# A state-space phase with its B and C rows brought to GpSimd by DMA instead of by TensorE and ScalarE

**Profiler page.** One profiled execution on the slowest core, in us unless ns is written; L12 is line 12 of the kernel. 1 busy time (PEld: TensorE's weight loads), 2 busy tenths in 40 slices (PEclk: granted clock), 3 DMA queues, 4 the chain that ended last, 5 costly groups with the idle time before them and its releaser, 6 DMA issues. The chain is left out here.

```text
span 5612.1 us, 115070 instructions
## 1 busy us (share of the span) xinstructions
PE 5032.5 (90%) x35572; PEld 2620.9 (47%) x35572; DVE 4228.8 (75%) x7371; ACT 3587.7 (64%) x6073; POOL 3942.2 (70%) x3460
## 2 busy tenths in 40 slices
PE   6777699999999999999999999999999966777798
PEld 2323255555555555555555555555555522332243
DVE  5777577877787778777878787878787835777666
ACT  5666467677766776777667766776677645666333
POOL 5777677777777777777777777777777715877400
PEclk8999899999999999999999999999999978999899
DMA  0000233334333443334333443334333300000000
GB/s 25 1 1 0 64 97 98 96 99 111 99 96 95 109 105 96 95 98 112 101 95 97 109 106 95 97 97 114 99 97 97 99 18 11 1 1 0 19 6 9
DMA packets 288616, 401.74 MB, mean 72 GB/s; under 512 B 99673, under 2 KB 107341, under 8 KB 288021
## 3 DMA queue, kind: packets, MB, share of 16 engines
q1 hardware_dynamic: 288468, 400.27, 28.3%
HBM read 24.72 MB, written 2.10 MB: 5 GB/s over the span
## 5 line engine op out<-in xcount | busy, mean ns | idle before, releaser
L1436 POOL TENSOR_TENSOR at_qn<-at_t,at_rn 128x512 f32<-128x512 f32 x768 | 961.4, 1273 | 575.9 <-ACT at_rn L1171 410.4
L1179 ACT ACTIVATE at_pr<-at_sc 128x384 f32<-128x384 f32 x768 | 396.3, 516 | 660.7 <-DVE at_sc L1306 660.2
L1302 DVE TENSOR_REDUCE at_mx<-at_bank_s 128x4 f32<-128x384 f32 x768 | 424.9, 553 | 510.8 <-PE at_bank_s L1006 509.4
L1006 PEld LDWEIGHTS at_bank_s<-at_qk 64*64 64x64 f32 x12288 | 530.7, 133 | 581.0 <-issue 581.0
L645 POOL TENSOR_TENSOR s_hc<-s_h,s_csb 128x512 f32<-128x512 f32 x512 | 637.0, 1268 | 234.1 <-DVE s_h L549 208.0
L1443 POOL TENSOR_TENSOR at_pr<-at_pr,at_rden 128x384 f32<-128x384 f32 x768 | 634.9, 827 | 219.4 <-DVE at_rden L1325 218.8
L1006 PE MATMUL at_bank_s<-at_qk 64*64 64x96 f32 x12288 | 676.0, 249 | 0.0
L262 PE MATMUL s_bank_y<-s_hc,ident 128*128 128x512 f32 x1024 | 543.6, 658 | 56.7 <-DVE s_y L507 56.7
L1417 POOL TENSOR_TENSOR at_sq<-at_sq 128x512 f32<-128x512 f32 x384 | 487.4, 1269 | 96.0 <-ACT at_sq L1161 96.0
L1016 PEld LDWEIGHTS at_bank_t<-ident,at_pr 128*96 128x96 f32 x3072 | 346.1, 126 | 405.1 <-issue 383.4
L1320 DVE TENSOR_REDUCE at_den<-at_pr 128x4 f32<-128x384 f32 x768 | 422.1, 550 | 142.9 <-ACT at_pr L1179 134.9
(11 more groups left out here) (189 smaller groups left out, 9703.4 us busy)
## 6 DMA issues: line engine op xcount, KB each, us to landing
at_qk<-at_qn SPq DMA_DIRECT2D x1536, 128.0 KB, 2.4
at_vals<-at_vtok SPq DMA_DIRECT2D x384, 192.0 KB, 2.5
at_vals<-at_vtok SPq DMA_DIRECT2D x384, 128.0 KB, 2.5
at_vals<-at_vtok SPq DMA_DIRECT2D x288, 64.0 KB, 2.1
at_xs<-xT SPq DMA_DIRECT2D x48, 128.0 KB, 2.3
at_w_qk<-in_at_w_qkv SPq DMA_DIRECT2D x96, 64.0 KB, 2.1
at_fs<-xT SPq DMA_DIRECT2D x48, 128.0 KB, 2.2
at_xs<-xT SPq DMA_DIRECT2D x48, 127.8 KB, 2.4
```

The source lines that it names most:

```text
L1006: mm = pe.matmul(bank_s[f][rows, i * KB:(i + 1) * KB], qk[rows, r, u, 0, LOOK + c:LOOK + c + QB], qk[rows, r, u, 1, c:c + KB], start=False ...
L1436: pool.tensor_tensor(qn[:, j, half, :], t[:, j, 2 * half, :], rn[:, :], ALU.mult)\
```

**Timings so far.**

| | before |
|---|---|
| median of 3 runs | 5614.18 us |
| profiled execution, own time | 5614.01 us |
| its span | 5612.1 us |
| mean granted TensorE clock | 0.966 |
| TensorE busy | 5032.5 us (90%) |
| VectorE busy | 4228.8 us (75%) |
| GpSimd busy | 3942.2 us (70%) |
| ScalarE busy | 3587.7 us (64%) |

**Computes.**

```python
xz = x @ W_in.T
xc, z = jnp.split(xz, 2, axis=-1)
xc = silu(depthwise_conv(xc, W_conv))            # 4 taps, causal
dbc = xc @ W_xproj.T
dlt, Bm, Cm = dbc[..., :R], dbc[..., R:R + 16], dbc[..., R + 16:]
delta = jax.nn.softplus(dlt @ W_dt.T + b_dt)
A = -jnp.exp(A_log)
deltaA = jnp.exp(delta[..., None] * A)
deltaBx = delta[..., None] * Bm[:, :, None, :] * xc[..., None]
h = dA * h + dBx                                  # scan over the tokens, for each channel and state
y = einsum('bdn,bn->bd', h, c) + xc * D
y = (y * silu(z)) @ W_out.T                       # then the residual and a layer norm
```

**Patch.** Rows for GpSimd (all 16 C rows and 4 of the B rows of a sequence) are no longer picked by TensorE and copied by ScalarE. ScalarE copies the 32 projected rows once (f32) to `rows`; SyncE stores them to a DRAM tensor (64 KB), and later brings each row back with a DMA that repeats it over 128 partitions (256 KB each, 20 per sequence). `bank_c` is gone, and its bank becomes a second `bank_b`. TensorE issues the pick of state n+1 ahead of the accumulation of state n, where it was issued in state n. The skip step (`skip_sum`) is done before the scan of state 3 and the gate before GpSimd's product of state 3, where both came behind. The step-size chain (projection of dlt, magnitude, logarithm, bound, excess, clamp, `step_size`, `input_step`) is moved one state earlier. Two semaphores are merged, and one that nobody waited for is left out.

```diff
-        bank_b, bank_c = m.bank("bank_b"), m.bank("bank_c")
+        bank_b = [m.bank("bank_b0"), m.bank("bank_b1")]
...
+        rows = m.sb("rows", [ROWS, T])
...
+            def store_rows(it, par):
+                sp.wait_ge(rows_ready.sem, rows_ready.at(it, 1))
+                sp.nop(nofuse=True)
+                sp.dma_start(rows_dram[par], rows[:, :]).then_inc(rows_stored.sem, 16)
+
+            def load_b(it, par, n):
+
+                before = 2 * (n // SHARED - HELD) + 2
+                if dBp_ready.positive(it, before):
+                    sp.wait_ge(dBp_ready.sem, dBp_ready.at(it, before))
+                    sp.nop(nofuse=True)
+                sp.dma_start(bsb[:, held(n), :], rows_dram[par, n, :].partition_broadcast(P))\
+                  .then_inc(b_loaded[held(n)].sem, 16)
+
+            def load_c(it, par, n):
+
+                if hc_ready.positive(it, 2 * (n - RING) + 2):
+                    sp.wait_ge(hc_ready.sem, hc_ready.at(it, 2 * (n - RING) + 2))
+                    sp.nop(nofuse=True)
+                sp.dma_start(csb[:, n % RING, :], rows_dram[par, NSTATE + n, :].partition_broadcast(P))\
+                  .then_inc(c_loaded[n % RING].sem, 16)
+
+            def body(it, q, n0):
+                par = n0 % 2
+                sp.wait_ge(rows_stored.sem, rows_stored.at(it, 16))
+                sp.nop(nofuse=True)
+                for n in range(NSTATE):
+                    if shared(n + SHARED - 1):
+                        load_b(it, par, n + SHARED - 1)
+                    load_c(it, par, n)
+                    if n0 < LAST and n == 11:
+                        store_rows(it + 1, 1 - par)
...
         @block.tensor
+            def pick_row(it, par, n):
+
+                o = own_index(n)
+                if dBx_ready.positive(it, 2 * o - 2):
+                    pe.wait_ge(dBx_ready.sem, dBx_ready.at(it, 2 * o - 2))
+                pe.matmul(bank_b[o % 2][:, :], pick[:, n, :], bc[:, par, :], start=True, stop=True)\
+                  .then_inc(b_ready.sem, 1)
...
-                pe.wait_ge(bc_ready.sem, bc_ready.at(it, 1))
                 for n in range(NSTATE):
-                    if not shared(n):
-                        o = own_index(n)
-                        if dBx_ready.positive(it, 2 * o):
-                            pe.wait_ge(dBx_ready.sem, dBx_ready.at(it, 2 * o))
-                        pe.matmul(bank_b[:, :], pick[:, n, :], bc[:, par, :], start=True, stop=True)\
-                          .then_inc(b_ready.sem, 1)
-                    i = copy_index(n)
-                    if c_copied.positive(it, i):
-                        pe.wait_ge(c_copied.sem, c_copied.at(it, i))
-                    pe.matmul(bank_c[:, :], pick[:, NSTATE + n, :], bc[:, par, :],
-                              start=True, stop=True).then_inc(c_ready.sem, 1)
-                    if shared(n + AHEAD):
-                        pe.wait_ge(c_copied.sem, c_copied.at(it, i + 1))
-                        pe.matmul(bank_c[:, :], pick[:, n + AHEAD, :], bc[:, par, :],
-                                  start=True, stop=True).then_inc(c_ready.sem, 1)
+                    if n == NSTATE - 1:
+                        if more:
+                            pe.wait_ge(bc_ready.sem, bc_ready.at(it + 1, 1))
+                            pick_row(it + 1, 1 - par, 0)
+                    elif not shared(n + 1):
+                        pick_row(it, par, n + 1)
                     if n >= LAG:
                         accumulate(it, n - LAG)
...
         @block.scalar
+            def copy_rows(it):
+                if rows_stored.positive(it, 0):
+                    act.wait_ge(rows_stored.sem, rows_stored.at(it, 0))
+                act.activation(rows[:, :], bank_w[0][0:ROWS, :], ACT.Copy).then_inc(rows_ready.sem, 1)
...
-                    i = copy_index(n)
-                    act.wait_ge(c_ready.sem, c_ready.at(it, i + 1))
-                    if hc_ready.positive(it, 2 * (n - RING) + 2):
-                        act.wait_ge(hc_ready.sem, hc_ready.at(it, 2 * (n - RING) + 2))
-                    act.activation(csb[:, n % RING, :], bank_c[:, :], ACT.Copy).then_inc(c_copied.sem, 1)
-                    if shared(n + AHEAD):
-                        act.wait_ge(c_ready.sem, c_ready.at(it, i + 2))
-                        if dBp_ready.positive(it, 2 * (n // SHARED)):
-                            act.wait_ge(dBp_ready.sem, dBp_ready.at(it, 2 * (n // SHARED)))
-                        act.activation(bsb[:, :], bank_c[:, :], ACT.Copy).then_inc(c_copied.sem, 1)
...
         @block.vector
+                    if n0 >= 1 and n == LAG:
+                        skip_sum(it - 1, 1 - par)
                     for c in range(HALVES):
                         k = n * HALVES + c
                         ve.wait_ge(dA_ready.sem, dA_ready.at(it, k + 1))
...
-                    if n0 >= 1 and n == LAG:
-                        skip_sum(it - 1, 1 - par)
...
         @block.gpsimd
                     if shared(n + 2):
                         input_products(it, par, n + 2)
+                    if n == LAG and n0 >= 1:
+                        gate(it - 1, 1 - par)
...
-                    if n == LAG and n0 >= 1:
-                        gate(it - 1, 1 - par)
                     if n0 < LAST:
+                        if n == 11:
+                            step_size(it + 1, 1 - par, 0)
                         if n == 12:
-                            step_size(it + 1, 1 - par, 0)
+                            step_size(it + 1, 1 - par, 1)
                         if n == 13:
-                            step_size(it + 1, 1 - par, 1)
-                        if n == 14:
                             input_step(it + 1, 1 - par)
```

More of the change, by code:

```diff
@@ L51, in counter, with state_space_phase @@
         return Counter(self.ctx, self.nc, self.prefix + name, per)
-def state_space_phase(nc, prefix, signals, turn, xT, x_dram, const, w):
+def state_space_phase(nc, prefix, signals, turn, xT, x_dram, const, w, rows_dram):
     NSTATE = 16
@@ L63, in state_space_phase @@
     SHARED = 4
-    AHEAD = 3
+    ROWS = 2 * NSTATE
+    HELD = 2
     OWN = NSTATE - NSTATE // SHARED
-    COPIES = NSTATE + NSTATE // SHARED
     with ExitStack() as ctx:
@@ L71, in state_space_phase @@
         diag = m.sb("diag", [P, TAPS, HALVES, P])
-        pick = m.sb("pick", [BCR, 2 * NSTATE, P], BF16)
+        pick = m.sb("pick", [BCR, NSTATE, P], BF16)
         part = m.sb("part", [P, 2])
@@ L95, in state_space_phase @@
         csb = m.sb("csb", [P, RING, T])
-        bsb = m.sb("bsb", [P, T])
+        bsb = m.sb("bsb", [P, HELD, T])
         dBx = m.sb("dBx", [P, 2, HALVES, T])
@@ L115, in state_space_phase @@
         a_ready = signals("a_ready")
-        diag_ready = signals("diag_ready")
         taps_ps = signals("taps_ps")
-        w_conv_ready = signals("w_conv_ready")
+        taps_ready = signals("taps_ready", 2)
         conv_ps = signals("conv_ps", 2)
@@ L128, in state_space_phase @@
         bc_ready = signals("bc_ready")
+        rows_ready = signals("rows_ready")
+        rows_stored = signals("rows_stored", 16)
         dlt_ready = signals("dlt_ready")
@@ L142, in state_space_phase @@
         b_ready = signals("b_ready", OWN)
-        c_ready = signals("c_ready", COPIES)
-        c_copied = signals("c_copied", COPIES)
+        b_loaded = [signals(f"b_loaded{r}", 16 * NSTATE // SHARED // HELD) for r in range(HELD)]
+        c_loaded = [signals(f"c_loaded{r}", 16 * NSTATE // RING) for r in range(RING)]
         dA_ready = signals("dA_ready", NSTATE * HALVES)
@@ L171, in shared, with held, b_landed, c_landed @@
         def shared(n):
-            return n % SHARED == AHEAD
+            return n % SHARED == SHARED - 1
         def own_index(n):
             return n - n // SHARED
-        def copy_index(n):
-            return n + (n + AHEAD) // SHARED
+        def held(n):
+            return n // SHARED % HELD
+        def b_landed(it, n):
+            return b_loaded[held(n)].sem, b_loaded[held(n)].at(it, 16 * (n // SHARED // HELD + 1))
+        def c_landed(it, n):
+            return c_loaded[n % RING].sem, c_loaded[n % RING].at(it, 16 * (n // RING + 1))
         def passes(eng, body):
@@ L201, in _ @@
             sp.dma_start(a_log[:, :, :], w["a_log"]).then_inc(loaded.sem, 16)
-            sp.dma_start(pick[:, :, :], w["pick"]).then_inc(loaded.sem, 16)
+            sp.dma_start(pick[:, :, :], w["pick"][:, 0:NSTATE, :]).then_inc(loaded.sem, 16)
             sp.dma_start(w_out[:, :, :], w["w_out"]).then_inc(loaded.sem, 16)
@@ L206, in _ @@
             sp.wait_ge(loaded.sem, 16 * N_LOADS * (turn + 1))
+            sp.nop(nofuse=True)
[19 more added lines that the diff above has]
+                sp.wait_ge(rows_stored.sem, rows_stored.at(it, 16))
+                sp.nop(nofuse=True)
+                for n in range(NSTATE):
[4 more added lines that the diff above has]
+                        store_rows(it + 1, 1 - par)
+            store_rows(BASE, 0)
```

(60 more changed lines are left out.)

**Forecast.** The prediction took waits between engines to bound the state-space pass: 11 us won less 2.5 us coming back, 8.5 us per pass, over 16 passes 136 us, so 5614 - 136 = 5478 us, between 5430 and 5545.

**After the run.** Change in run time: -3.4%.

| | before | after |
|---|---|---|
| median | 5613.57 us (4 runs) | 5422.61 us (4 runs, 5418.89 to 5426.67) |
| ratio, 95% interval | 1 | 0.966 (0.9644 to 0.9675) |
| profiled execution, own time | 5614.01 us | 5421.0 us |
| its span | 5612.1 us | 5419.2 us |
| mean granted TensorE clock | 0.966 | 0.967 |

What follows compares the result with a forecast made beforehand.

Steps and rivals of the forecast that it cites:

- the waits between engines bound a pass: State-space pass of 74.8 us: no engine is full, TensorE, VectorE and GpSimd each busy 58 to 59 us, ScalarE 47.
- the late skip step: State-space pass: the accumulation waits 4.19 us for it and the next pick stands behind, giving VectorE's largest wait, 4.90 us.
- about 8 of 10.0 us per pass: State-space pass: the part of VectorE's wait for picked B rows that the change was to remove.
- the 2.11 us for the row of state 6: State 6: this wait is not won, since the scan behind it waits for an exponential issued after the SiLU block.
- the copies ScalarE loses: State-space pass: ScalarE's dropped copies were said to lie off the path of the waits; no size given.
- about 3 of 4.0 us per pass: State-space pass: the part of VectorE's wait for u to be won by making u one state earlier.
- What comes back: State-space pass: about 2.5 us return, as GpSimd keeps 59.33 us of work with little slack and one copy is added.
- The 11 us: State-space pass: the gain per pass from B rows (about 8 us) and u (about 3 us), before anything comes back.
- The extra copy: State 7: one copy more stands in front of its exponentials, counted within the about 2.5 us that come back.
- The row loads: State-space pass: 20 loads fall where the DMA share is 0.00, with four buffers ahead; no wait expected.
- The rival: State-space pass: 20 row loads at 4.2 us, not overlapped, make it 84 us, kernel 5761 us; chance of slower 0.07.

**Why the kernel got faster, and where the forecast went wrong.**

**Main cause.** The kernel is 191 us faster (5613.57 to 5422.61 us) because VectorE stopped waiting. Over both state-space phases its wait for the B row picked by TensorE went from 154.4 us to none that the trace names, and its wait for u, made by GpSimd, from 67.5 to 30.3 us. A pass went from 74.8 to 61.9 us while the work of VectorE and GpSimd stayed (about 57 and 59 us). Three parts of the change carry it: the order of the steps, the rows by DMA, and the second bank with the early pick. They help one another. The last column is what the two phases alone lost in the profiled run, from VectorE's first multiplication by a B row to its last:

| kernel | time, us | gain, us | two phases, us |
|---|---|---|---|
| before, with skip step and gate moved | 5573.1 | 42 | 40 |
| and with the step sizes one state earlier | 5521.36 | 95 | 100 |
| and with the rows for GpSimd by DMA | 5475.02 | 141 | 138 |
| and with the second bank and the early pick (the whole change) | 5422.61 | 191 | 194 |
| only the rows for GpSimd by DMA | 5593.85 | 22 | 18 |

So the order of the steps is worth about half of the gain, without any DMA. The rows by DMA are worth 22 us by themselves and 46 us (5521.36 to 5475.02; 38 by the last column) once the order is mended; they also free the bank in which the early pick, worth 52 us with its second bank, puts its row.

Why the rows by DMA are worth more in company can be read from the same waits over both phases. By themselves they took 22.6 us from the wait for the picked row (154.4 to 131.8), but the wait for u grew by 17.6 us (67.5 to 85.1). With u made one state earlier they took 46.1 us from the wait for the row (121.6 to 75.5), and only 13.1 us came back as a wait for u (17.6 to 30.7).

**Which wait bounds a pass.** The forecast said that no engine is full and that the waits between engines bound a pass. Right: VectorE's work fell by 13.2 us in the whole kernel and GpSimd's by 0.1 us, and the time fell by 3.4%. The Trainium skill, page "Perfetto Trace Analysis", section "Identifying the Most-Contended Engine", says to take the engine with the highest occupancy as the bottleneck and to optimize it first. Occupancy alone tells little in this case: in a pass of 74.8 us GpSimd was busy for 59.33, TensorE for 58.22 and VectorE for 58.00 us, and the first 95 us of the gain came from order alone, without taking work from any of them. Here the measurement decides, and the list of waits named the cause.

**The B rows.** The forecast: the late skip step blocks an accumulation, and the next pick stands behind it; about 8 of 10.0 us per pass go, and the 2.11 us for the row of state 6 are not won, since the scan waits for an exponential behind the SiLU block. The mechanism is right. All of the wait for the row went, 154.4 us over 16 passes, and 15.4 us came back as a longer wait for exponentials (19.5 to 34.9 us), so 8.7 us per pass against about 8. At state 6 the scan still waits 2.99 us, as forecast. Two things were left out. TensorE's granted clock was 0.50 for 3 us behind the late skip step, so that the blocked accumulation took 3.45 us where it takes 1.88 us at 1.00; and the convolution's matmuls stood ahead of the pick as well. That the skip step and the gate matter was shown both ways: moving these two alone gained 42 us, putting both back in the changed kernel lost 33 us. They were not moved one without the other.

The forecast also said that the copies ScalarE loses lie off this path. With each row still picked in its own state this does not hold: there, taking away the picks and copies of the C rows shortened the wait for the B row by 46.1 us over both phases. With the early pick it was not tried, since that needs the bank.

**u.** The forecast: one state earlier takes about 3 of 4.0 us per pass. It took 2.3 us (67.5 to 30.3 us over 16 passes). But the part is worth more than that: with the step sizes put back alone the kernel lost 60 us, 3.8 us per pass, and the wait for u was 86.5 us over both phases, above the 67.5 us of before. VectorE, no longer held by the picks, comes to it earlier. To price a part by the wait seen before the change was too low here.

**What comes back.** This is the step that failed: "Against these 11 us about 2.5 us come back, since GpSimd keeps its 59.33 us of work and gets little slack". The 11 us came out right: rows and u together gave (154.4 - 15.4 + 37.2) / 16 = 11.0 us per pass. What came back was far less than 2.5 us. VectorE's scans waited for GpSimd for 6.0 us over both phases, against 2.1 us before, that is 0.2 us per pass more, and VectorE idled for another 3.6 us, 0.2 us per pass, with no releaser named. GpSimd's full load is not free, though. It shows in the wait for u, of which 1.9 us per pass are left where the forecast had left about 1 us; in the kernel with 2.5 us less of GpSimd's work per pass this wait fell from 30.3 to 10.9 us over both phases. Held against the forecast's own terms, GpSimd's load took back about 0.9 + 0.2 = 1.1 us per pass by both ways together, and not 2.5 us. That the four buffers of h and the earlier u let GpSimd lag behind without holding the scans is how the program reads; no run changed the number of buffers.

The extra copy that was to stand in front of the exponentials of state 7 costs nothing that shows: the scan of state 7 begins at 260.46 us without a wait. Without the 2.5 us the forecast's own sum is 11 x 16 = 176 us, that is 5438 us. The other 15 us it had no term for: VectorE's work is 13.2 us shorter, and its wait for the logarithm in the step-size chain fell from 18.4 to 10.8 us, against which stand the 7.5 us that came back.

**The row loads.** The forecast expected no wait for them, and named a load of 4.2 us that isn't overlapped as the way to a slower kernel; it gave no row for that price. A load of a C row lands in 3.1 us (256 KB) and a load of a shared B row in 4.2 us, but four C buffers let a load begin about three states ahead, and no wait of GpSimd's multiplications by these rows ends on a DMA in either phase. The rival did not come about.

**What bounds a pass now** is not one engine alone. With 2.5 us of GpSimd's work taken out of each pass the kernel took 5407.23 us, about 1 us less per pass, and VectorE's wait for u fell by 1.2 us per pass. So of GpSimd's last 2.5 us about 1 us counts, by way of u. For the rest VectorE's 57.3 us of work and its wait of 3 us behind ScalarE's SiLU block are the likely bound; a shorter SiLU block was not tried.

**What to carry to other kernels.**

Where several engines are each busy for three quarters of a loop, look at the program order of the engine that serves the others: a small operation that others wait for (here a pick of 0.4 us) should be issued ahead of anything that may wait, and here that took a second buffer. Price such parts together and not one by one: a wait that is taken away uncovers the next one. With the rows by DMA alone the wait for u grew from 31.7 to 42.2 us in a phase, and so these rows were worth 22 us alone and about 40 us once u came earlier. For an engine that comes near to full, look for the waits that end on it before subtracting anything: at 59.2 of 61.9 us GpSimd held VectorE's scans for 0.4 us per pass and its first multiplication, through u, for 1.9 us, and taking 2.5 us of its work away gained about 1 us.

**What the runs showed of the hardware.**

- A DMA that repeats a 2 KB row from DRAM over 128 partitions (256 KB written) landed in 3.1 us, with a minimum of 2.9 and a maximum of 5.0 us over 256 of them, while VectorE and GpSimd were busy for 57.3 and 59.2 of 61.9 us. The same kind of load for the B rows took 4.2 us (3.2 to 5.3 us over 64 of them); the traces do not show why.
- TensorE's granted clock was 1.00 while it was busy from 355.0 to 357.7 us, and 0.50 (1.2 GHz) from 362 to 365 us, after an idle time of 4.19 us. Four f32 matmuls 128x512 took 3.45 us there and 1.88 us at 1.00. An idle time of this length was not always followed by it: with the skip step put back, the four matmuls took 3.77 us after 4.13 us of idling in one pass, and 1.98 us after 3.89 us in another.
- At a DMA share of 0.28 to 0.31 the work of VectorE was not slower: its scan took 1205 ns (1206 ns at a share of 0.00), its multiplication 676 ns (680 ns). GpSimd's product took 1274 ns against 1267 ns. That the DMA's side of SBUF doesn't disturb the engines' side is what the Trainium skill's page "SBUF — State Buffer", section "SBUF: two separate sides", states, and this trace agrees within 0.6%.
